# A four-layer graph network on one core: x searched in quarters, the first z one block sooner, the last product in halves

**Profile.** The page is one execution under the profiler, slowest core; times in us unless marked ns, Lnnn a source line. Parts: engine busy times, 40 slices in busy tenths (PEclk is TensorE's granted clock), DMA queues, the critical chain, the costliest instruction groups (busy, mean ns, idle before and its releaser), DMA issues.

```text
span 2144.9 us, 34158 instructions
## 1 busy us (share of the span) xinstructions
PE 2106.8 (98%) x13652; PEld 1179.8 (55%) x13652; DVE 1189.4 (55%) x2478; ACT 515.2 (24%) x926; POOL 48.2 (2%) x115
## 2 busy tenths in 40 slices
PE   5999999999999999999999999999999999999998
PEld 5889999944445444444444444554444444444444
DVE  7888888745335334433754764574453354354356
ACT  7988877512002002101310100010010000010000
POOL 0000000000000000000000000000000000000000
PEclk9999999999999999999999999999999999999999
DMA  9999999746653763565466256466637736746793
GB/s 328 403 366 342 346 306 291 272 199 217 245 205 121 254 248 133 216 242 199 155 244 250 112 213 244 162 225 256 240 119 274 259 134 229 264 170 231 258 368 129
DMA packets 114332, 507.61 MB, mean 237 GB/s; under 512 B 12800, under 2 KB 18560, under 8 KB 70272
## 3 DMA queue, kind: packets, MB, share of 16 engines
q1 hardware_dynamic: 112256, 499.14, 63.9%
q0 software_dynamic: 1920, 6.29, 0.9%
HBM read 434.08 MB, written 71.30 MB: 236 GB/s over the span
## 4 chain that ended last, share of the span: by engine, by line
PE 93%; DVE 4%; ACT 2%; issue 1%; DMA 1%; SPq 0%; DVEq 0%; POOL 0%; ACTq 0%
PE bank L1147 27%; PE bank L1149 27%; PE bank L1148 27%; PE bank L1158 4%; PE bank L1252 2%; PE bank L1237 2%; DMA x_f<-x 1%; ACT ysum L608 1%; DVE y_part L843 1%; ACT blocks L640 0%; DVE blocks L809 0%; PE bank L1227 0%; DVE blocks L803 0%; PE bank L1222 0%; PE bank L1283 0%
## 5 line engine op out<-in xcount | busy, mean ns | idle before, releaser
L1147 PE MATMUL bank<-blocks,x_parts 128*128 128x512 f16 (+1 forms) x3836 | 1180.3, 322 | 12.3 <-DVE blocks L809 9.8
L1148 PE MATMUL bank<-blocks,x_parts 128*128 128x512 f16 (+1 forms) x3836 | 1180.3, 322 | 0.0
L1149 PE MATMUL bank<-blocks,x_parts 128*128 128x512 f16 (+1 forms) x3836 | 1179.7, 322 | 0.0
L843 DVE SCALAR_TENSOR_TENSOR y_part<-bank,x_undo,y_part 128x512 f32<-128x512 f32 x545 | 408.1, 749 | 668.2 <-PE bank L1149 667.3
L1147 PEld LDWEIGHTS bank<-blocks,x_parts 128*128 128x128 f16 x3836 | 375.6, 98 | 304.3 <-DVE x_parts L1046 10.2
L1149 PEld LDWEIGHTS bank<-blocks,x_parts 128*128 128x128 f16 x3836 | 375.7, 98 | 292.3
L1148 PEld LDWEIGHTS bank<-blocks,x_parts 128*128 128x128 f16 x3836 | 375.6, 98 | 292.0 <-issue 10.7
L809 DVE TENSOR_TENSOR blocks<-bank,blocks 128x512 f16<-128x512 f32 x256 | 171.7, 684 | 36.2 <-ACT blocks L640 34.2
L1158 PE MATMUL bank<-ident,blocks 128*128 128x128 f32 x1024 | 157.5, 278 | 14.6 <-DVE blocks L803 14.6
L661 ACT ACTIVATE z<-y_part,z_scale 128x512 f16<-128x512 f32 x48 | 34.6, 722 | 550.8 <-DVE y_part L843 429.0
L640 ACT ACTIVATE blocks<-bank 128x512 f16<-128x512 f32 x256 | 150.0, 596 | 55.6 <-PE bank L1158 52.2
(11 more groups left out here) (112 smaller groups left out, 907.4 us busy)
## 6 DMA issues: line engine op xcount, KB each, us to landing
blocks<-adjT SPq DMA_DIRECT2D x343, 1024.0 KB, 4.8
blocks<-adj SPq DMA_DIRECT2D x128, 512.0 KB, 6.4
adjT<-blocks SPq DMA_DIRECT2D x256, 256.0 KB, 5.9
x_f<-x POOLq DMA_DIRECT2D x16, 256.0 KB, 5.0
x<-x_f POOLq DMA_DIRECT2D x8, 256.0 KB, 3.7
result<-x_f SPq DMA_DIRECT2D x8, 256.0 KB, 4.4
mat<-mats SPq DMA_DIRECT2D x1, 512.0 KB, 6.6
mat<-mats SPq DMA_DIRECT2D x1, 192.0 KB, 5.1
```

The costliest lines, as they stand in the source:

```text
L843: nc.vector.scalar_tensor_tensor(y_part[:, i, :], src, x_undo[:, s % 2, c:c + 1], y_part[:, i, :], ALU.mult, ALU.add).then_inc(s_evict, 1)
L1147: nc.tensor.matmul(to, x_parts[:, s % 2, k, 0, :], head, start=start, stop=False)
L1148: nc.tensor.matmul(to, x_parts[:, s % 2, k, 0, :], tail, start=False, stop=False)
L1149: return nc.tensor.matmul(to, x_parts[:, s % 2, k, 1, :], head, start=False, stop=stop)
```

**Timings so far.**

| what | value |
|---|---|
| median of three runs | 2148.21 us (2146.23 to 2149.6) |
| profiled execution, its own time | 2146.69 us |
| its span | 2144.9 us |
| PE busy | 2106.8 us, 98% |
| DVE busy | 1189.4 us, 55% |
| ACT busy | 515.2 us, 24% |
| chain that ended last, by engine | PE 93%, DVE 4%, ACT 2%, DMA 1% |
| L1006, maximum over 128x512, mean of one | 682 ns |

**Task.**

```python
def _layernorm(x, axis=-1, eps=1e-05):
    m = jnp.mean(x, axis=axis, keepdims=True)
    v = jnp.var(x, axis=axis, keepdims=True)
    return (x - m) / jnp.sqrt(v + eps)
...
    # L0: three rounds of  v = mlp_uv(adj @ u);  u = mlp_vu(adj @ v);  the last v is returned
    # L1: relu((inv_deg * (a*adj + (1-a)*I)) @ x @ W.T + b)
    # L2: x @ W_self.T + (adj @ x) @ W_neigh.T + b
    # L3: h = relu(adj @ (f1 * (adj @ (x @ W1))));  adj @ (f2 * (adj @ (h @ W2)))
    x = _layernorm(x + L0(x, adj))
    x = _layernorm(x + L1(x, adj))
    x = _layernorm(x + L2(x, adj))
    x = _layernorm(x + L3(x, adj))
    return x
```

**Patch.** x is loaded by four transfers instead of two, and VectorE takes the maximum of each quarter. In the first sweep, the `z` of chunk 0 is issued on VectorE after the tail of block (4, 0) instead of after that of block (4, 1); that of the other chunks stays. The last product of all writes the two halves of its columns to two banks, one after the other, and eviction, z, transposes, residual addition and row statistics of the last chunk are each done by halves. The rest of the normalization and the store stay whole.

```diff
-            for i in range(2):
-                sp.dma_start(x_f32[:, x_half(i), :], x_v[:, x_half(i), :]).then_inc(s_x[i], 16)
+            for i in range(X_PARTS):                      # X_PARTS = 4
+                sp.dma_start(x_f32[:, x_part(i), :], x_v[:, x_part(i), :]).then_inc(s_x[i], 16)
...
-            for i in range(2):
+            for i in range(X_PARTS):
                 dve.wait_ge(s_x[i], 16)
-                nc.vector.tensor_reduce(half_max[:, i:i + 1], x_f32[:, x_half(i), :], axis=AX.XY, op=ALU.max,
+                nc.vector.tensor_reduce(x_part_max[:, i:i + 1], x_f32[:, x_part(i), :], axis=AX.XY, op=ALU.max,
                                         apply_absolute_value=True).then_inc(s_hmax, 1)
-            dve.wait_ge(s_hmax, 2)
-            nc.vector.tensor_reduce(part_max[:, :], half_max[:, :], axis=AX.X, op=ALU.max).then_inc(s_pmax, 1)
+            dve.wait_ge(s_hmax, X_PARTS)
+            nc.vector.tensor_reduce(part_max[:, :], x_part_max[:, :], axis=AX.X, op=ALU.max).then_inc(s_pmax, 1)
...
-                    if (j, q) == (0, 1) and i:
+                    if (j, q) == (0, int(i > 1)) and i:
                         z_of_first(i - 1)
...
+            def end_in_halves():                          # VectorE
+                n, f = NPROD - 1, FINISHES - 1
+                v = PRODUCTS[n]
+                z_free(dve, f)
+                for h in range(2):
+                    dve.wait_ge(s_fill, N0 + n + 1 + h)
+                    dve.wait_ge(s_evict, evictions(N0 + n) + h)
+                    nc.vector.scalar_tensor_tensor(half(y_part[:, v.i, :], h), acc[(n + h) % ACCS][:, :CHUNK // 2],
+                                                   x_undo[:, v.s % 2, v.c:v.c + 1], half(y_part[:, v.i, :], h),
+                                                   ALU.mult, ALU.add).then_inc(s_evict, 1)
+                    dve.wait_ge(s_evict, evictions(N0 + n) + h + 1)
+                    nc.vector.tensor_tensor(half(z, h), half(y_part[:, v.i, :], h), half(undo_row[:, v.i, :], h),
+                                            ALU.mult).then_inc(s_endz, 1)
+                dve.wait_ge(s_reload, 16 * nth(("uv_norm", "out"), f // CHUNKS, place_of(f // CHUNKS - 1, v.i)))
+                for h in range(2):
+                    js = slice(h * ROWS // 2, (h + 1) * ROWS // 2)
+                    dve.wait_ge(s_endlin, h + 1)
+                    nc.vector.tensor_tensor(y[:, js, :], tiles3((m2, m1)[h][:, :])[:, :ROWS // 2, :],
+                                            x_f32[:, rows(v.i), :][:, js, :], ALU.add).then_inc(s_endy, 1)
+                    dve.wait_ge(s_endy, h + 1)
+                    for j in range(js.start, js.stop):
+                        last = nc.vector.bn_stats(stats[:, j, :], y[:, j, :])
+                last.then_inc(s_stats, 1)
...
+            def last_product():                           # TensorE
...
+                for h in range(2):
+                    js = slice(h * ROWS // 2, (h + 1) * ROWS // 2)
+                    to = tiles3(acc[(n + h) % ACCS][:, :])[:, :ROWS // 2, :]
+                    for k in range(ROWS):
+                        last = add_up(v.s, ROWS * v.c + k, to, src[:, js, k, 0, :], src[:, js, k, 1, :],
+                                      k == 0, k == ROWS - 1)
+                    last.then_inc(s_fill, 1)
+
+            def last_turned():                            # TensorE
+                m2_free(FINISHES - 1)
+                for h in range(2):
+                    pe.wait_ge(s_endz, h + 1)
+                    for j in range(ROWS // 2):
+                        at = h * ROWS // 2 + j
+                        last = nc.tensor.transpose((m2, m1)[h][:, j * P:(j + 1) * P], z[:, at * P:(at + 1) * P],
+                                                   ident[:, :])
+                    last.then_inc(s_endlin, 1)
```

More of the change, by code:

```diff
@@ L26 @@
 REGIONS = 3
+X_PARTS = 4
 ACCS = 5
@@ L316, in build @@
         inv_degree = sb("inv_degree", [P, TILES], f32)
-        half_max = sb("half_max", [P, 2], f32)
+        x_part_max = sb("x_part_max", [P, X_PARTS], f32)
         part_max = sb("part_max", [P, 1], f32)
@@ L345, in build @@
         m0, m1, m2 = banks[6], banks[7], banks[5]
-        s_x = [sem(f"x_half{i}_loaded") for i in range(2)]
+        s_x = [sem(f"x_part{i}_loaded") for i in range(X_PARTS)]
         s_w = sem("weights_loaded")
@@ L410, in build @@
         s_new = sem("new_x_ready")
-        s_hmax = sem("x_half_max_ready")
+        s_hmax = sem("x_part_max_ready")
         s_pmax = sem("partition_max_ready")
@@ L421, in build @@
         s_out = sem("out_stored")
+        s_endz = sem("last_z_half_ready")
+        s_endlin = sem("last_half_turned")
+        s_endy = sem("last_half_added")
         block = ctx.enter_context(nc.Block())
@@ L435, in rows, with x_part @@
             return slice(i * ROWS, (i + 1) * ROWS)
-        def x_half(i):
-            return slice(i * TILES // 2, (i + 1) * TILES // 2)
+        def x_part(i):
+            return slice(i * TILES // X_PARTS, (i + 1) * TILES // X_PARTS)
         def tiles3(flat):
@@ L475, in evictions, with half @@
             return whole + max(0, n - N0)
+        def half(v, h):
+            return v[:, h * CHUNK // 2:(h + 1) * CHUNK // 2]
         def z_free(eng, f):
@@ L1110, in _ @@
             for n in range(NPROD + STEPS):
-                if n < NPROD:
+                if n < NPROD - 1:
                     v = PRODUCTS[n]
                     add_whole(N0 + n, acc[n % ACCS][:, :], v.s, v.i, v.c, v.first)
+                if n == NPROD - 1:
+                    end_in_halves()
                 for f, at in finishing(n):
-                    if at == 0:
+                    if at == 0 and f < FINISHES - 1:
                         if f >= CHUNKS and f % CHUNKS == 0 and kind_of(f) in SCALED:
@@ L1126, in _ @@
                         bias3(f)
-                    if kind in NORM and at == (4 if kind == "uv_norm" else 1):
+                    if kind in NORM and at == (4 if kind == "uv_norm" else 1) and f < FINISHES - 1:
                         to_norm(f)
@@ L1208, in product @@
                 whole(v.s, v.c, slot[v.slot], acc[n % ACCS][:, :])
+            def last_product():
+                n = NPROD - 1
+                v = PRODUCTS[n]
+                if v.load is not None:
+                    pe.wait_ge(s_slot[v.slot], 16 * v.load)
+                pe.wait_ge(s_xtail, parts_made(v.s, v.c))
+                pe.wait_ge(s_evict, evictions(N0 + n - ACCS + 2))
+                src = slot[v.slot]
+                for h in range(2):
[14 more added lines that the diff above has]
+                    last.then_inc(s_endlin, 1)
             def layer1(f):
@@ L1333, in _ @@
             for n in range(NPROD + STEPS):
-                if n < NPROD:
+                if n < NPROD - 1:
                     product(n)
+                elif n == NPROD - 1:
+                    last_product()
                 for f, at in finishing(n):
@@ L1347, in _ @@
                             x_transposed(f)
-                        if at == 1:
+                        if at == 1 and f < FINISHES - 1:
                             linear(f)
+                        elif at == 1:
+                            last_turned()
 def kernel(**inputs):
```

**Outcome.** Change in run time: -0.17%.

The changed kernel took 2143.76 us (median of 22 runs, 2143.27 to 2146.31) where the kernel before took 2147.86 us beside it (median of 22 runs, 2145.99 to 2149.60). The ratio is 0.9983 with a 95% interval of 0.9977 to 0.9989, which is 2.4 to 4.9 us less.

What follows compares the result with a forecast made beforehand. The prediction took TensorE to bound the kernel, busy for 98% of the span. Savings of 0.3 + 0.9 + 1.1 = 2.3 us off 2148.2 gave 2145.9 us, with a range of 2142.8 to 2148.9.

Steps and rivals of the forecast that it cites:

- three terms: Savings forecast at three TensorE pauses: 0.3 us at the start, 0.9 us at row chunk 1's z, 1.1 us at the end.
- the third: The forecast saving from loading and searching x in quarters before the first products: 0.3 us.
- That TensorE's standstills decide: Whole kernel: TensorE is busy for 98% of the span, so what counts is how long it stands still.
- The end: After the last bank's eviction: halves overlap with matmuls and VectorE work, about 2.75 us for 3.9, so 1.1 us less.
- The start: Before the first products, which wait for x's scale: searching quarters removes 0.48 us idle, less extra fixed costs, saving 0.3 us.
- the pause for `z`: Row chunk 1: TensorE lost 2.6 us waiting; z starts about 1.8 us earlier, of which 0.9 us was counted.
- The way to slower: Extra x transfers delay tile loads, displaced work holds up transposes, small operations eat the end's gain: about 2149.7 us; slower 0.04.

**Why the prediction was right in direction and range, and where its terms missed.**

The main cause of the gain is that TensorE lost less time at two places: waiting for the first chunk's `z`, which now stands one block sooner (1.2 us in the traces), and behind the last product, whose row end is worked off in halves (1.24 us). With these two parts and x still in halves the kernel took 2144.34 us, against 2148.02 for the kernel before beside it. The prediction said 2145.9 us from a gain of 2.3 us, with a range of 2142.8 to 2148.9; measured were 2143.76 us and about 4 us less. So the direction and the range held, but the gain was nearly twice the one forecast: two of the three terms came close, the third arrived at another place than was reasoned, which is luck, and about 1.3 us stood in no term.

**That TensorE's standstills decide held.** A late `z` cost TensorE a pause, and 1.2 us of the 1.8 us saved there reached the end of the first sweep: from TensorE's first multiplication with x to the region sums of the sweep's last tile all five traces with the early `z` took 398.3 us, where four of the five without took 399.5 us. The estimate was 0.9 us.

**The end held closely.** The estimate was 1.1 us; from the last eviction to the last store's issue it went from 6.22 to 4.98 us, 1.24 us less, and 1.23 us less with that part alone. The three extra operations of VectorE cost less than what the overlap hid.

**The start missed.** The prediction counted 0.3 us for the search in quarters, on the step that the products wait for the search's end. They do not, in these traces. The search ended 0.4 us sooner with quarters alone, but the multiplication did not start sooner, because GpSimd's reduction over the partitions started no earlier than 7.5 to 7.8 us after GpSimd's cast of the identity, in all eight traces that have it, which in six of them was 0.5 us or more after the search's end. In the other two it followed the search by 0.14 us, but there ScalarE went from the second tile's magnitudes to x's first split without idle time. When that first reduction was replaced by a plain copy, it started 0.06 us after the search's end; then ScalarE held x's first split until 19.9 us, with halves as with quarters. The idle half microsecond of VectorE was slack, because two other engines were later.

**What the sum left out was the clock.** The prediction took the pause for `z` as its own length. With the end alone in halves, the granted clock was half from 70.0 to 73.4 us, after a pause of TensorE of 2.60 us, and the first sweep took 1.6 us longer. It did not fall in the trace of the kernel before, from which the estimate was made, nor after the short pause in any of the five traces with the early `z`. With 44 unused multiplications inside the pause and nothing else changed, the kernel before took 2146.27 us instead of 2147.58, and the one with the end alone 2145.61 instead of 2146.43. So the earlier `z` probably saves, besides 1.2 us, a fall that some executions of the kernel before have, and this would be the 1.3 us or so that the three terms leave of the gain. That the fall happens is shown in one trace, and in none of the kernel before; its share in the medians rests on these two differences, 1.3 and 0.8 us. The first has an interval that still touches zero, and the second is only 0.4 us when each run is counted from the kernel before beside it. The Trainium skill, "TensorE: Matmul & The Clock Gate", Part 1, says that the clock is half by default and that activity releases it; the filled pause, in which the clock stayed at 1.00, agrees, but the clock also stayed at 1.00 in two of the three traces with the pause unfilled.

**The way to slower did not come.** The quarters' transfers did not make the kernel slower (with them alone it took 2146.64 us against 2148.02), the displaced scaling took back at most the 0.6 us between pause and sweep, and the halves at the end paid for themselves.

A remainder of 0.3 us stays open: in the three traces with x in quarters, TensorE is busy for 199.6 of the 200 us between 1100 and 1300 us, in the seven with halves for 199.3, far from anything that the change touches. In the kernel before VectorE stands still for 0.46 us ahead of a `z` that starts at 1252.72 us, and TensorE waits 0.44 us for this `z`; the changed kernel's trace has neither. So the 0.3 us counted for the quarters did arrive, but here and not at the start. Why was not tried.

**What to carry to other kernels.**

When a wait of the bottleneck engine is short, ask which engine is the next to be late before counting on an earlier producer: here VectorE's search had GpSimd and then ScalarE behind it, and both traces showed that as idle time put down to "issue" and as an order on ScalarE. A pause of TensorE can cost more than its length, so compare the granted clock behind it in more than one execution. And where medians and one pair of traces disagree by more than the traces' parts explain, look for something that happens in only some executions.

**What the runs showed of the hardware.**

GpSimd's first reduction over the partitions never started within 7.4 us of the plain operation before it (7.47 to 7.83 us in eight traces, with the search's end between 18.16 and 19.00 us), and in four of them the profile shows nothing that it waited for; a copy in the same place started after 6.11 us, 0.06 us after the search's end. The Trainium skill, "GPSIMD Engine Reference", section 2.1 "Instruction dispatch", says that the first call to a freshly loaded function pays a load of about 6 us without a visible instruction. The traces agree in kind and show 1.5 to 1.8 us more, counted from the end of the cast; that it is this load was not shown.

With the copy the 11 runs of the changed kernel lay within 0.39 us of each other, where the 22 runs with the reduction spread over 3.0 us. The reduction alone does not make this spread: with it in place, the end in halves and the pause for `z` filled, 11 runs lay within 0.79 us.

TensorE's clock could fall after a pause of 2.60 us, but did not in each execution: after that same pause it stayed at full in two traces and fell in a third, about 1.2 us after the multiplications had begun again. In the traces of the kernel before and of the changed one it was half over the first multiplications with x too, from about 20 to 27 us, and that cost the sweep nothing: 399.54 us with it, 399.52 in the trace with quarters alone, where it was at full.
